# Splitting the next layer's weights on VectorE, and unread products in the draining rounds, in a chain of four attention layers

**Profile.** The page is one execution under the profiler, slowest core; times in us unless marked ns, Lnnn a source line. Parts: engine busy times, 40 slices in busy tenths (PEclk is TensorE's granted clock), DMA queues, the critical chain, the costliest instruction groups (busy, mean ns, idle before and its releaser), DMA issues. The chain is left out here.

```text
span 547.1 us, 11115 instructions; the slowest of 8 cores (536.9 to 547.1 us)
## 1 busy us (share of the span) xinstructions
PE 501.8 (92%) x3853; PEld 395.9 (72%) x3853; DVE 381.6 (70%) x1033; ACT 319.2 (58%) x713; POOL 224.2 (41%) x308
## 2 busy tenths in 40 slices
PE   6899999999998699999997999999998898899886
PEld 6678899898887599998987786344446553667665
DVE  3499998899986788987785567678525881455325
ACT  3366766566754676666675444467754577254833
POOL 3067656655650676665487025142111023200530
PEclk8699999999999999999998998599999999989979
DMA  7941014121121011112200246201000010004000
GB/s 172 330 158 60 4 55 135 59 98 44 35 71 47 2 58 59 59 41 69 96 1 2 81 140 185 54 10 42 16 1 0 7 73 4 0 1 155 2 12 11
DMA packets 15755, 33.48 MB, mean 61 GB/s; under 512 B 2610, under 2 KB 7571, under 8 KB 15316
## 3 DMA queue, kind: packets, MB, share of 16 engines
q1 hardware_dynamic: 15268, 31.98, 18.8%
q10 hardware_dynamic: 432, 0.79, 0.6%
HBM read 29.76 MB, written 0.13 MB: 55 GB/s over the span
## 5 line engine op out<-in xcount | busy, mean ns | idle before, releaser
L456 POOL TENSOR_TENSOR probs<-probs,denom 128x512 f32<-128x512 f32 x64 | 66.7, 1042 | 56.8 <-DVE denom L862 56.5
L449 POOL TENSOR_TENSOR w_lo<-lent,w_hi 128x512 fp32r<-128x512 f32 x32 | 41.5, 1295 | 26.3 <-DVE w_hi L386 15.2
L851 DVE CUSTOM_DVE_ANT_0 junk<-bank,zeros,lk_logit 128x512 bf16<-128x512 f32 x64 | 47.6, 744 | 5.3 <-PE bank L35 3.6
L1617 DVE CUSTOM_DVE_ANT_0 l1masked<-bank,l1mask 128x512 f32<-128x512 f32 x64 | 41.5, 689 | 13.0 <-PE bank L1438 8.4
L728 ACT ACTIVATE probs<-bank,neg_max 128x512 f32<-128x512 f32 x64 | 44.0, 688 | 9.0 <-DVE neg_max L851 9.0
L868 DVE TENSOR_TENSOR pt_lo<-bank,pt_hi 128x512 fp32r<-128x512 f32 x64 | 43.6, 681 | 5.0 <-ACT pt_hi L739 4.9
L610 PE MATMUL bank<-ident,probs 128*128 128x128 f32 x256 | 39.5, 277 | 7.4 <-POOL probs L456 7.2
L1559 ACT ACTIVATE l1pt<-bank 128x512 f32<-128x512 f32 x64 | 34.7, 595 | 19.6 <-PE bank L1469 19.1
L739 ACT ACTIVATE pt_hi<-bank 128x512 fp32r<-128x512 f32 x64 | 38.1, 595 | 12.5 <-PE bank L610 12.5
L610 PEld LDWEIGHTS bank<-ident,probs 128*128 128x128 f32 x256 | 29.8, 141 | 15.7 <-POOL probs L456 11.8
L704 ACT ACTIVATE k_hi<-bank,cols 128x512 fp32r<-128x512 f32 x32 | 22.0, 688 | 31.2 <-PE bank L35 31.1
(11 more groups left out here) (417 smaller groups left out, 1592.1 us busy)
## 6 DMA issues: line engine op xcount, KB each, us to landing
lent<-in_kv_dram SPq DMA_DIRECT2D x15, 512.0 KB, 3.4
fcraw<-in_wq_dram SPq DMA_DIRECT2D x9, 256.0 KB, 4.4
wo_raw<-in_wo_dram SPq DMA_DIRECT2D x1, 2048.0 KB
wo_raw<-in_wo_dram SPq DMA_DIRECT2D x8, 256.0 KB, 3.7
fcraw<-in_fc_dram SPq DMA_DIRECT2D x2, 1024.0 KB, 7.7
fcraw<-in_l_w_dram SPq DMA_DIRECT2D x2, 1024.0 KB, 5.1
fcraw<-in_mlp_dram SPq DMA_DIRECT2D x2, 1024.0 KB, 6.3
fcraw<-in_wq_dram SPq DMA_DIRECT2D x1, 1536.0 KB, 19.2
```

The lines of the kernel that those rows point to most:

```text
L449: pool.tensor_tensor(w_lo[:, p % 2, at:at + 2], raw, w_hi[:, p % 2, at:at + 2].bitcast(FP32), ALU.subtract).then_inc(w_split, 1)
L456: pool.tensor_tensor(probs[:, g % RING, :], probs[:, g % RING, :], denom[:, at].broadcast_to([P, S]), ALU.mult)\
L851: dve.tensor_tensor_reduce(out=junk[:, g % 2, :], in0=s_bank(g), in1=zeros[:].broadcast_to([P, S]), scale=-SC0, scalar=lk_logit[:, qt, h:h ...
L1617: dve.tensor_tensor_reduce(out=masked[:, n % 2:n % 2 + 1, :], in0=s_bank(n).rearrange("p (c k) -> p c k", c=1), in1=mask[:, qt:qt + 1, :], ...
```

**Starting point.**

- time, median of 3 runs: 550.4 us (548.82 to 552.99)
- the profiled execution's own time: 548.87 us
- its span, slowest core: 547.1 us (the cores: 536.9 to 547.1 us)
- mean granted TensorE clock of that core: 0.955 (the cores: 0.955 to 0.981)
- TensorE products busy: 501.8 us (92%)
- VectorE busy: 381.6 us (70%)
- ScalarE busy: 319.2 us (58%)
- GpSimd busy: 224.2 us (41%)

**Task.**

```python
# third layer: 16 heads of 16, 256 queries, 512 keys
a = layer_norm(ctx, ln_gamma, ln_beta)
Q, K, V = heads(x @ Wq.T), heads(a @ Wk.T), heads(a @ Wv.T)
scores = where(mask, einsum('bhtd,bhsd->bhts', Q, K) * HEAD_DIM**-0.5, -inf)
out = einsum('bhts,bhsd->bhtd', softmax(scores), V) @ Wo.T
x = x + tanh(gate) * out

# fourth layer: 16 heads of 16; the queries are the layer's own tokens, the keys are the context and those tokens
h = concatenate([ctx, x], axis=1)                      # 512 + 256 keys
q, (k, v) = x @ q_w + q_b, split(h @ kv_w + kv_b)
attn = softmax(where(full_mask, einsum('bkhd,bnhd->bhkn', q, k) / DH, -inf))
out = einsum('bhkn,bnhd->bkhd', attn, v) @ out_w + out_b + x
out = rmsnorm(out, postnorm_w)
return gelu(out @ mlp_w1 + mlp_b1) @ mlp_w2 + mlp_b2 + x
```

**Modification.** VectorE copies the next weights' high parts, one piece at each of steps 1 and 2 of a round from round 3 on, behind that step's maxima; ScalarE no longer does. TensorE runs one unread product ahead of each step of rounds 4 to 6 (12 in the third layer, 9 in the fourth). They write a bank that the scores used, so TensorE first waits, at the start of round 4, until the last maxima have been read.

```diff
@@ class SplitWeights
+    def high_copies(self, dve, pieces):
+        for i in pieces:
+            if i < self.pieces:
+                if i == 0:
+                    dve.wait_ge(self.loaded, 16 * len(self.sources))
+                dve.tensor_copy(self.hi[:, i, :], self.raw[:, i, :]).then_inc(self.high_done, 1)
+
@@ key_masked_attention, TensorE
             for G in range(2, NG + 3):
+                if G == NG:
+                    pe.wait_ge(max_done, NG * NS)
                 for step in range(STEPS):
+                    if G >= NG:
+                        idle_products(pe, sh, sh.one(0), 1)
                     for x in products_due((G - 2) * STEPS + step):
                         av(*x)
@@ key_masked_attention, ScalarE
                     if G - 2 < NG:
                         exp(G - 2, s)
-                    if s % 3 == 1 and G >= 3:
-                        next_weights.high(act, (2 * G - 6 + s // 3,) if s // 3 < 2 else ())
@@ key_masked_attention, VectorE
                         dve.reciprocal(inv[:], back_sb[:].rearrange("p t (h d) -> p t h d", h=4)[:, :, :, HD]).then_inc(inv_ready, 1)
+                    if G >= 3 and step in (1, 2):
+                        next_weights.high_copies(dve, (2 * G - 7 + step,))
```

**Forecast.** ScalarE's exponentials were taken to set the pace in the third and fourth layers' later rounds. The terms -1.3 - 0.6 + 0.8 + 1.4 + 0.4 - 1.0 gave -0.3 us, so 550.1 us, 8 in 10 between 546.5 and 553.5.

**After the run.** The kernel now needs 3.4% more time.

The changed kernel takes 569.1 us (median of 6, 562.69 to 570.94) against 549.86 us of before in the same comparison: 1.0338 times as long, with an interval of 1.0243 to 1.0433.

The account below looks back on a forecast made before the run.

Parts of the forecast that it names:

- The products may hold the clock up: Before the 520 to 525 us clock fall: more products may hold the clock for part of the output product, -1.0 us, uncertain.
- The new wait: Start of round 4: TensorE, held until round 3's last maximum, starts 0.7 us later in each layer, +1.4 us together.
- The products, 0.28 us each: Added unread products: 12 in the third layer cost +0.8 us, 9 in the fourth more or less fit TensorE's idle time.
- ScalarE without copies: Copies among the exponentials leave ScalarE, half their time counted saved: fourth layer -1.3 us (four copies), third -0.6 us (two).
- GpSimd's last two subtractions end later: Last round: copies move behind VectorE's copy of the last products, so GpSimd's subtractions and last scaling end later, +0.4 us.
- The strongest way to the other side: Both layer ends: products keep the clock up, ScalarE's time saved in full, about 544.5 us; faster by over 1% given 0.07.

**Why the prediction was wrong.**

The prediction was 550.1 us, no change that counts; measured were 569.1 us, 1.034 times the time of before.

**The main cause.** It is the wait for the last maxima at the start of the drain (rounds 4 to 6, which have no new scores) and the unread products behind it, together. At TensorE's stop of 0.8 to 0.9 us, or within 2.2 us after it, TensorE's granted clock goes from 1.00 to 0.50 in some cores (5 of 16 drains, eight cores in two layers, in the profile of the changed kernel), and stays there 17 to 24 us, to the end of the layer. At half the clock TensorE sets the pace and ScalarE waits: the fourth layer's exponentials took 25.1 us in a core that fell and 18.9 in one that did not. The metric is the slowest of eight cores, so a few falls are enough. With the wait alone (the copies on VectorE, no products) the kernel took 1.002 times the time of before, with the products but without the stop (written to a bank that comes free earlier) 1.012, with neither 0.998, with both 1.034. Were the two independent, both together would make about 1.002 + 1.012 - 0.998 = 1.016.

**How the 19 us come about, an estimate.** At the full clock the whole change costs a core about 4.3 us: over four stretches (the third layer's exponentials, from there to the fourth layer's turned input, the fourth's exponentials, from there to the final block's norm) core 5, which fell in neither kernel at the start of round 4 and in both at the fourth layer's end, took 59.3 us before (21.6, 9.9, 18.4 and 9.4) and 63.6 us after (23.8, 10.8, 18.9 and 10.1). A fall in the fourth layer adds 6.2 us (25.1 against 18.9), one in the third about 10 (32.2 against 23.8 for the exponentials and 12.4 against 10.8 behind them, in core 2). Both falls in one core would then make some 21 us, one 10 to 14.

Left out is the stretch from the fourth layer's turned input to its first exponential: it took 28.9 to 30.5 us before and 29.0 to 31.9 after, the longer times where a fall of 3.4 to 6.8 us lies in it, in one core of eight before and in five after. It isn't tied to the wait: with the copies alone seven cores of eight have that fall, with the copies and the wait none.

That the slowest cores have two falls was not seen in a profile, but their mean clocks point that way: in an execution of 569.74 us the slowest core had 567.9 us at a mean clock of 0.920, that is 2 x (1 - 0.920) x 567.9 = 91 us at half the clock, against 2 x (1 - 0.955) x 547.1 = 49 us in the slowest core profiled before; the 42 us between them would fit two falls of about 21 us. It is no proof, as the cores of before had anything from 20 to 49 us at half the clock, and in the profiles some cores also stood at 0.81 for 15 us at a time.

**The steps of the prediction, one by one.**

- *The products may hold the clock up, -1.0 us.* This is the step that failed: the clock wasn't held up but fell, and 1 us was booked as a gain where falls of 17 to 24 us cost a core 6 to 10 us each. The prediction looked for the clock where it was low before, at the layer's end, and took more work on TensorE as good for it. It didn't ask what a new stop in the middle of a dense stretch does to the clock. The products with the stop gave falls in every variant; without the stop there was none in 16 drains. Nor did products decide at the layer's end: with the copies alone the clock stayed up there in all eight cores, and with products but no stop it fell there in four.
- *The new wait, +0.7 us in each layer.* As a delay it was about right: with the wait added to the copies alone the exponentials took 1.0 us longer in the third layer and 0.6 in the fourth. It was priced only as a delay; what it does to the clock was put at nothing, and with the products behind it that was its main price.
- *The products, 0.28 us each, +0.8 us in the third layer and nothing in the fourth.* The term was mis-sized. 0.28 came from a run of five in a row, where a new one starts before the one ahead has ended; among other products one takes 0.43 us from its start to the next instruction's, and 0.72 at half the clock. With the products added without a stop, the third layer's exponentials took 1.5 us longer, the stretch behind them 0.9 and the fourth's 1.0: 3.4 us in place of 0.8. The timed difference is 1.4%, some 8 us, and isn't all theirs: of the 7.3 us between the mean spans of cores 4 to 7 in the two profiles, 2.5 lie ahead of the third layer's exponentials, where the change hasn't begun, and 1.7 behind the fourth's, where these four cores fell for 3.4 us at the layer's end and those with the copies alone did not.
- *ScalarE without copies, -1.3 us in the fourth layer and -0.6 in the third.* The sizes held: with the copies alone on VectorE the exponentials took 16.9 us in place of 18.4 and 21.1 in place of 21.6. That was in part luck. The prediction let four copies of the fourth layer and two of the third stand among exponentials; in the slowest core before it is six (starts at 507.48 to 519.98 us, exponentials at 502.1 to 520.5) and all four (446.56 to 455.28, exponentials at 440.1 to 461.8), and of their 0.62 to 0.66 us each well under half was saved.
- *GpSimd's last two subtractions end later, +0.4 us.* This held: from the last products' copy to the last scaling it was 3.48 us after and 2.96 before, 0.5 us more.
- *The strongest way to the other side* was named as a faster kernel, 544.5 us, with the clock kept up by the products. The clock was the right place to look, but the danger lay on its other side.

**Two rivals that fell.** That the products bring the clock down by themselves: without the stop there was no fall, at 1.012 (in the fourth layer in the same bank, with only the awaited count changed). That the width of the products behind the stop decides: with 128 columns in place of 512 the kernel still took 1.026, with falls in 8 of 16 drains.

**What stays open.** Why a core falls in one drain and not in the next, at the same stop, and why products behind the stop make falls more frequent (13 of 32 drains with a stop of 0.8 to 0.9 us and products straight behind it, 3 of 32 with the stop and no products in round 4, each from one execution of a kernel) was not settled. The stop's length isn't what tells. The drains of the kernel before have stops of 0.7 and 0.9 us too, 3 to 4 us into round 4, where TensorE waits for an exponential, and one of 16 fell behind them, for 10.2 us; behind a stop of 0.83 us at the fourth layer's last exponentials all eight cores fell, for 3.4 to 6.8 us.

**What to carry to other kernels.**

Price a new semaphore wait on TensorE not only by its length: read the granted clock of every core in the stretch behind it, for the slowest of eight cores needs only one that falls. Filler products want a place to write that is free when they start; if they have to wait for it, the filler brings the gap that it was to fill. When two parts of a change meet in one stretch, time each alone: here the wait cost 0.4% and the products 1.4% over the copies alone, and together they cost 3.6%.

**What the runs showed of the hardware.**

In the drains the granted clock stood at 1.00 or 0.50 (2.4 or 1.2 GHz); where it fell at the start of round 4, it did so within 2.2 us after a stop of 0.3 to 0.9 us, with TensorE otherwise busy. (Outside the drains some cores of die 0 also stood at 0.81 for 15 us at a time.) The Trainium skill, in "TensorE: Matmul & The Clock Gate", Part 1 on the clock gate, describes these two levels of a gate that follows TensorE's activity; the trace agrees with the levels. The same section says that sustained activity releases the gate. Here the trace differs, and decides: at 0.50 TensorE was busy 5.00 of 5.00 us in window after window, up to 24 us, and in these long falls the clock came back only at the layer's end; falls of 3.4 us ended within the drain. A full busy column didn't show that the clock would rise.

It was also unexpected that the copies alone, without wait and products, left the clock at 1.00 at the fourth layer's end in all eight cores, where all eight fell in the profile of before (to 0.61 in the slowest core's window from 525 to 530 us). In the kernel before that fall came 0.2 to 1.2 us behind the stop of 0.83 us at the last exponentials; with the copies alone TensorE's longest stop in that drain was 0.41 us. That the shorter stop kept the clock up was not tested.
